# Token-embedding sums in another order, and conv and copies shared out anew, in a one-core vision tower

### What is the reference?

```python
def _L0_tok_ref(x, gamma, beta, W, b):          # 8 images, 64 patches each: 512 tokens of 192
    tokens = _patchify(_shifted_concat(x), 16)  # 16*16*15 = 3840 features a token
    return jnp.einsum('bnd,de->bne', _layernorm(tokens, gamma, beta), W) + b

def _L0_attn_ref(u, W_in, conv_w, conv_b, dt_bias, A_log, D_param, norm_w, W_out):
    zxbcdt = u @ W_in.T
    z, xBC = zxbcdt[..., :D_INNER], zxbcdt[..., D_INNER:D_INNER + CONV_DIM]      # 384, 512
    dt = jax.nn.softplus(zxbcdt[..., D_INNER + CONV_DIM:] + dt_bias)
    xBC = silu(causal_depthwise_conv(xBC, conv_w, taps=4) + conv_b)
    ...
    Y = _ssd(x * dt[..., None], -jnp.exp(A_log) * dt, Bm, Cm, CHUNK)
    y = (Y + x * D_param[:, None]).reshape(b, L, D_INNER) * jax.nn.silu(z)
    y = y * jax.lax.rsqrt(jnp.mean(y * y, axis=-1, keepdims=True) + 1e-05) * norm_w
    return y @ W_out.T

h = _L0_tok_ref(x, ...)
h = h + _L0_attn_ref(_layernorm(h), ...)
h = h + _L0_ffn_ref(_layernorm(h), ...)         # 9 experts, top 1 beside a common one
```

### What does the change do?

Beta's sums are made in sets of one or two chunks at chunks 0, 1, 3, 5 and 7, wide products before narrow ones. The squares' sums of the last chunks go before beta's, and the last chunk's product before gamma's; beta's sums are finished before gamma's, and the product of chunk 0 for tiles 2 and 3 goes behind both. ACT copies both parts of turned `u`. The last conv chunk (n = 3) gets its last tap and its other taps for both halves in one instruction each, behind the other chunks; the Silu table is loaded after the last taps.

```diff
--- before.py
+++ after.py
@@ -58,7 +58,7 @@
 
 
 WARM = 3
-BETAS = {0: (0,), 2: (1, 2), 4: (3, 4), KT - 1: (5, 6, 7)}
+BETAS = {0: (0,), 1: (1,), 3: (2, 3), 5: (4, 5), KT - 1: (6, 7)}
 TB = (1, 2, 5, 6)
 LN1 = ((1, 2), (5, 7))
 LAST = 96
@@ -579,7 +579,8 @@
 
                 act.wait_ge(u_turned, half + 1)
                 cols = HALF[half]
-                act.activation(uT[0:DH, 0, cols], ps[0:DH, LN1[half][0], cols], ACT.Copy).then_inc(uT_ready[half], 1)
+                for k in range(2):
+                    act.activation(uT[0:DH, k, cols], ps[0:DH, LN1[half][k], cols], ACT.Copy).then_inc(uT_ready[half], 1)
 
             first_shift(0)
             for t in range(KT):
@@ -587,10 +588,10 @@
                     first_shift(t + 1)
                 square_pixels(t, 0)
             keep_square_rows(0)
+            act.wait_ge(beta_rows_ready, 1)
+            act.activation(beta_rows[:], ps[:, 7, 0:2 * D], ACT.Copy).then_inc(beta_rows_copied, 1)
             act.wait_ge(gamma_rows_ready, 1)
             act.activation(part[:, 0:D], ps[:, 4, 0:D], ACT.Copy).then_inc(gamma_rows_copied, 1)
-            act.wait_ge(beta_rows_ready, 1)
-            act.activation(beta_rows[:], ps[:, 7, 0:2 * D], ACT.Copy).then_inc(beta_rows_copied, 1)
             act.wait_ge(gamma_sums_ready, 1)
             act.activation(csc[:, 0:D], ps[:, 4, D:2 * D], ACT.Copy).then_inc(csc_ready, 1)
             for t in range(KT):
@@ -604,8 +605,9 @@
             def last_tap(n, half):
 
                 c = (n + 3) % NC4
+                cols = HALF[half] if n < NC4 - 1 else slice(0, TOKENS)
                 act.wait_ge(xbc_ready, half * NC4 + n + 1)
-                act.activation(acc[:, c, HALF[half]], ps[:, c, HALF[half]], ACT.Identity,
+                act.activation(acc[:, c, cols], ps[:, c, cols], ACT.Identity,
                                bias=vec[:, V_CB + c:V_CB + c + 1],
                                scale=vec[:, V_CW + c * TAPS + TAPS - 1:V_CW + c * TAPS + TAPS]
                                ).then_inc(last_tap_ready, 1)
@@ -613,7 +615,7 @@
             def silu_conv(n):
 
                 c = (n + 3) % NC4
-                act.wait_ge(conv_ready, NC4 + n + 1)
+                act.wait_ge(conv_ready, NC4 + n)
                 if c == 3:
                     act.activation(acc[0:DS, c], acc[0:DS, c], ACT.Silu).then_inc(conv_silu_ready, 1)
                     act.activation(Ct[0:DS, :], acc[DS:P, c], ACT.Silu).then_inc(conv_silu_ready, 1)
@@ -624,7 +626,7 @@
                 act.wait_ge(z_ready, c + 1)
                 act.activation(zsT[:, c], ps[:, ZB[c]], ACT.Silu).then_inc(zs_ready, 1)
 
-            for n in range(NC4):
+            for n in range(NC4 - 1):
                 last_tap(n, 0)
             keep_turned(1)
             act.wait_ge(dt_projected, 1)
@@ -635,9 +637,9 @@
             link(act.activation(dta[:], dta[:], ACT.Exp, scale=-1.0))
             act.activation(dta[:], dta[:], ACT.Ln, bias=1.0).then_inc(softplus_ready, 1)
             last_tap(1, 1)
-            fetch_table(ACT.Silu)
             last_tap(2, 1)
             last_tap(3, 1)
+            fetch_table(ACT.Silu)
             for n in range(NC4):
                 silu_conv(n)
 
@@ -795,12 +797,6 @@
                 dve.scalar_tensor_tensor(h[:, i, 0:D], h[:, i, 0:D], rstd[:, i:i + 1], ps[:, 7, 0:D],
                                          ALU.mult, ALU.add).then_inc(h_ready, 1)
 
-            def keep_turned(half):
-
-                dve.wait_ge(u_turned, half + 1)
-                cols = HALF[half]
-                dve.tensor_copy(uT[0:DH, 1, cols], ps[0:DH, LN1[half][1], cols]).then_inc(uT_ready[half], 1)
-
             token_mean(0)
             token_variance(0)
             dve.wait_ge(csc_ready, 1)
@@ -815,7 +811,6 @@
             variances((0, 1))
             normalise((0, 1), 2, u_ready)
             token_mean(1)
-            keep_turned(0)
             token_variance(1)
             centred(2)
             centred(3)
@@ -829,11 +824,12 @@
             def conv(n, half):
 
                 c = (n + 3) % NC4
-                dve.wait_ge(last_tap_ready, half * NC4 + n + 1)
+                cols = HALF[half] if n < NC4 - 1 else slice(0, TOKENS)
+                dve.wait_ge(last_tap_ready, half * (NC4 - 1) + n + 1)
                 for k in range(1, TAPS):
                     w = vec[:, V_CW + c * TAPS + TAPS - 1 - k:V_CW + c * TAPS + TAPS - k]
-                    a3 = acc[:, c, HALF[half]].rearrange("p (b l) -> p b l", l=SEQ)[:, :, k:]
-                    p3 = ps[:, c, HALF[half]].rearrange("p (b l) -> p b l", l=SEQ)[:, :, 0:SEQ - k]
+                    a3 = acc[:, c, cols].rearrange("p (b l) -> p b l", l=SEQ)[:, :, k:]
+                    p3 = ps[:, c, cols].rearrange("p (b l) -> p b l", l=SEQ)[:, :, 0:SEQ - k]
                     ins = dve.scalar_tensor_tensor(a3, p3, w, a3, ALU.mult, ALU.add)
                     if k < TAPS - 1:
                         link(ins)
@@ -843,14 +839,12 @@
             conv(0, 0)
             normalise((2, 3), 4, u_ready)
             conv(1, 0)
-            keep_turned(1)
             conv(2, 0)
 
             dve.wait_ge(dt_turned, 1)
             dtb = vec[:, V_DTB:V_DTB + NH].unsqueeze(1).to_broadcast([P, TILES, NH])
             dt_rows = ps[:, 4, P:2 * P].rearrange("p (t n) -> p t n", n=QW)[:, :, 0:NH]
             dve.tensor_tensor(dtx[:], dt_rows, dtb, ALU.add).then_inc(dt_biased, 1)
-            conv(3, 0)
             conv(0, 1)
             dve.wait_ge(softplus_ready, 1)
             dve.wait_ge(a_ready, 1)
@@ -1110,12 +1104,15 @@
             def beta_sums(chunks):
                 for t in chunks:
                     pe.wait_ge(wtok_loaded[t], weights_landed(t))
-                    n = seen_rows(t)
-                    for s, wide in slot_pairs(t):
-                        c = V_BETA + s * KT + t
-                        last = quad(betas_done[0], n_beta, wide, 7, slice(0, wide * D),
-                                    vec[0:n, c:c + (wide - 1) * KT + 1:KT], wtok[0:n, t, s:s + wide])
-                        betas_done[0] += 1
+                for size in (2, 1):
+                    for t in chunks:
+                        n = seen_rows(t)
+                        for s, wide in slot_pairs(t):
+                            if wide == size:
+                                c = V_BETA + s * KT + t
+                                last = quad(betas_done[0], n_beta, wide, 7, slice(0, wide * D),
+                                            vec[0:n, c:c + (wide - 1) * KT + 1:KT], wtok[0:n, t, s:s + wide])
+                                betas_done[0] += 1
                 return last
 
             def gamma_sums(chunks):
@@ -1170,21 +1167,20 @@
                 if t == QUADS:
                     gamma_sums(range(QUADS))
                     square_sums(range(QUADS), 0)
+            square_sums(range(QUADS, KT), 0).then_inc(square_rows_ready, 1)
             beta_sums(BETAS[KT - 1]).then_inc(beta_rows_ready, 1)
-            square_sums(range(QUADS, KT), 0).then_inc(square_rows_ready, 1)
+            project(KT - 1, (0, 1)).then_inc(projected, 1)
             gamma_sums(range(QUADS, KT)).then_inc(gamma_rows_ready, 1)
-            project(KT - 1, (0, 1)).then_inc(projected, 1)
             token_squares(0)
+            pe.wait_ge(beta_rows_copied, 1)
+            mm(ps[:, 7, 0:D], ones[0:1], vec[0:1, V_TOKB:V_TOKB + D], start=True, stop=False)
             pe.wait_ge(gamma_rows_copied, 1)
             mm(ps[:, 4, D:2 * D], mean[:], part[:, 0:D], start=True, stop=True).then_inc(gamma_sums_ready, 1)
-            project(0, (2, 3))
-            pe.wait_ge(beta_rows_copied, 1)
-            mm(ps[:, 7, 0:D], ones[0:1], vec[0:1, V_TOKB:V_TOKB + D], start=True, stop=False)
             pe.wait_ge(pick_ready, 3 * QUADS)
             for k in range(2):
                 last = mm(ps[:, 7, 0:D], pick[:, k], beta_rows[:, k * D:(k + 1) * D], start=False, stop=(k == 1))
             last.then_inc(beta_sums_ready, 1)
-            for t in range(1, QUADS):
+            for t in range(QUADS):
                 project(t, (2, 3))
             square_sums(range(QUADS), 1)
             for t in range(QUADS, KT - 1):
@@ -1207,7 +1203,7 @@
 
                 c = (n + 3) % NC4
                 cols = HALF[half]
-                if half:
+                if half and n < NC4 - 1:
                     pe.wait_ge(conv_ready, n + 1)
                 for k in range(2):
                     last = mm(ps[:, c, cols], win[:, k, XC0 + c * P:XC0 + (c + 1) * P], uT[0:DH, k, cols],
@@ -1319,7 +1315,7 @@
                     last = mm(ps[b * SEQ:(b + 1) * SEQ, 3, i * SEQ:(i + 1) * SEQ], acc[0:DS, 3, t], Ct[0:DS, t],
                               start=True, stop=True, skip_group_check=True, tile_position=(0, b * SEQ))
             last.then_inc(cb_ready, 1)
-            pe.wait_ge(conv_ready, NC4 + 2)
+            pe.wait_ge(conv_ready, NC4 + 1)
             pe.wait_ge(dt_biased, 1)
             segments(0)
             segments(1)
```

### What did one profiled run look like?

The page is one execution under the profiler, slowest core; times in us unless marked ns, Lnnn a source line. Parts: engine busy times, 40 slices in busy tenths (PEclk is TensorE's granted clock), DMA queues, the critical chain, the costliest instruction groups (busy, mean ns, idle before and its releaser), DMA issues.

```text
span 128.6 us, 2478 instructions
## 1 busy us (share of the span) xinstructions
PE 116.2 (90%) x902; PEld 93.1 (72%) x902; DVE 67.0 (52%) x230; ACT 50.9 (40%) x133; POOL 39.8 (31%) x66
## 2 busy tenths in 40 slices
PE   5938999999998999988988999999999999999930
PEld 2314456887976776877775657999999999999930
DVE  1099991460998995587661767638233033111130
ACT  4144432721543999733023583003713522541300
POOL 7200000220296180002420006772556653433050
PEclk9999999999999999999999999999999999999998
DMA  3999999999999999998003000488463311100010
GB/s 60 355 404 397 324 315 267 247 283 293 304 326 311 283 281 304 312 314 217 3 5 122 0 0 26 103 91 147 139 90 51 59 25 31 47 7 0 4 34 20
DMA packets 13287, 21.23 MB, mean 165 GB/s; under 512 B 1752, under 2 KB 9290, under 8 KB 13274
## 3 DMA queue, kind: packets, MB, share of 16 engines
q1 hardware_dynamic: 11978, 18.95, 49.7%
q0 software_dynamic: 1152, 1.93, 9.3%
q10 hardware_dynamic: 144, 0.17, 0.9%
HBM read 19.51 MB, written 1.97 MB: 167 GB/s over the span
## 4 chain that ended last, share of the span: by engine, by line
PE 59%; DVE 20%; ACT 8%; DMA 5%; issue 2%; POOL 1%; SPq 1%; POOLq 0%; DVEq 0%
PE ps L1412 12%; PE ps L1399 8%; DVE arena L761 8%; PE ps L1382 6%; PE ps L1149 6%; PE ps L1403 5%; DMA arena<-wtok_dram 5%; PE ps L1363 4%; DVE arena L837 4%; PE ps L1103 3%; PE ps L1371 2%; PE ps L1311 2%; PE ps L1358 1%; DVE arena L899 1%; DVE arena L874 1%
## 5 line engine op out<-in xcount | busy, mean ns | idle before, releaser
L694 ACT ACTIVATE arena<-ps,b 128x128 f32<-128x128 f32 x48 | 13.2, 375 | 28.0 <-PE ps L1403 28.0
L451 POOL TENSOR_TENSOR rstd<-var,minus_half 128x2 f32<-128x2 f32 x8 | 5.5, 697 | 45.4 <-DVE var L783 24.5
L1412 PE MATMUL ps<-w,arena 128*128 128x192 f32 x96 | 17.0, 328 | 0.0
L1072 DVE SCALAR_TENSOR_TENSOR arena<-ps,arena 128x192 f32<-128x192 f32 x8 | 3.3, 418 | 25.3 <-PE ps L1412 21.0
L1149 PE MATMUL ps<-arena 128*128 128x193 f32 (+1 forms) x64 | 13.5, 343 | 2.8 <-DVE arena L761 2.8
L1412 PEld LDWEIGHTS ps<-w,arena 128*128 128x128 f32 x96 | 15.4, 190 | 0.2
L1149 PEld LDWEIGHTS ps<-arena 128*128 128x128 f32 (+1 forms) x64 | 10.2, 189 | 7.3 <-DVE arena L761 5.7
L761 DVE SCALAR_TENSOR_TENSOR arena<-arena,vec 128x192 f32<-128x192 f32 (+1 forms) x31 | 12.5, 418 | 1.6 <-ACT arena L564 0.7
L511 POOL DMA_INDIRECT out<-arena,tok_w x8 | 8.0, 1005 | 16.0 <-DVE arena L1072 15.2
L1399 PE MATMUL ps<-xr,w1a 128*128 128x128 f32 x96 | 12.0, 275 | 0.0
L496 POOL DMA_INDIRECT arena<-expert_rows,tok_u x8 | 7.9, 981 | 13.2 <-DVE tok_u L999 11.1
(11 more groups left out here) (183 smaller groups left out, 183.9 us busy)
## 6 DMA issues: line engine op xcount, KB each, us to landing
w<-w_dram SPq DMA_DIRECT2D x9, 576.0 KB, 12.6
w1a<-w1a_dram SPq DMA_DIRECT2D x9, 384.0 KB, 11.6
arena<-wtok_dram SPq DMA_DIRECT2D x7, 480.0 KB, 7.4
w1b<-w1b_dram SPq DMA_DIRECT2D x18, 96.0 KB, 11.9
arena<-xT_dram SPq DMA_DIRECT2D x6, 256.0 KB, 8.9
win<-win_dram SPq DMA_DIRECT2D x1, 676.5 KB, 11.2
token_base<-h SPq DMA_DIRECT2D x4, 96.5 KB, 3.5
expert_rows<-u SPq DMA_DIRECT2D x1, 384.0 KB, 2.6
```

What stands on the lines that cost most here:

```text
L694: last = act.activation(hT[:, j % 2, f * P:(f + 1) * P], ps[:, l1_bank(j, f), l1_cols(f)], ACT.Gelu, bias=bias[:, f:f + 1])
L1412: last = mm(ps[:, 4 + j % 2, 0:D], hT[:, j % 2, f * P:(f + 1) * P], w2[:, expert(j), f], start=(f == 0), stop=(f == FC - 1))
```

### How long did it take before?

| what | value |
|---|---|
| median of 3 runs | 130.02 us (129.99 to 130.15) |
| profiled execution: its time / the span in the trace | 130.69 us / 128.6 us |
| PE, DVE, ACT, POOL busy | 116.2, 67.0, 50.9, 39.8 us |
| mean granted clock of TensorE | 0.996 of full |
| chain that ended last | PE 59%, DVE 20%, ACT 8%, DMA 5% |
| DVE step of the weights, L761, 128x192 | 418 ns each, x31 |
| DVE conv tap, L837, 128x252 | 473 ns each, x24 |
| ACT last tap, L608, 128x256 | 559 ns each, x8 |

### What happened to the run time?

The edit hardly moved the run time (-0.41%).

The changed kernel took 129.59 us (129.49 to 129.64) against 130.02 us before: ratio 0.9959, 95% interval 0.9944 to 0.9973. It is 0.43 us faster, and 129.59 lies in the predicted range. In a second measurement the same kernel took 129.31 us against 130.07 us: 0.9943 (0.9926 to 0.9960).

The account below looks back on a forecast made before the run. PE was taken to bound the token stage and DVE the conv stage, the rest unchanged: 0.1 + 0.2 = 0.3 us less, so 129.7 us, range 129.0 to 130.4.

Parts of the forecast that it names:

- token stage, 0.1 us less: Token stage, PE on the chain: after a shorter last block and a late PE, better packing leaves about 0.1 us less.
- The last block: Last sums of the token stage, 2.47 us before: three of nine beta products move out, 0.3 to 0.5 us less.
- come 0.4 us late to chunk 6: Token stage: products moved forward fill partly used slack, so PE reaches chunk 6 about 0.4 us late.
- the better packing of wide and narrow products, about 0.1 us: Token stage, beta's sums: what remains as gain is better packing of wide and narrow products, about 0.1 us.
- u's second half 0.4 us earlier, the softplus at 43.1: Conv stage: without DVE's 0.41 us copy, u's second half, dt and softplus come about 0.4 us earlier, softplus ending about 43.1.
- 3.0 + 2.1: Conv stage, DVE's taps behind the softplus: six at about 0.50 us, and three over 504 columns at 0.71 us.
- most of what the merged taps save is lost in waiting: Conv stage: DVE now waits for the softplus, losing most of the merged taps' saving; end at 48.6 against 48.84, 0.2 us less.
- the Silu load moves within ACT's time: Conv stage, ACT: the Silu table load moves within ACT's time before the stage's end; no size of its own.
- The other side: Both stages: packing gives nothing, PE stays 0.4 us late at chunk 6, wide taps cost double: 130.4 us; slower had 0.2.

### Why was the prediction right in its direction and wrong in several of its sizes?

**The main cause.** The time fell from 130.02 to 129.59 us by two parts of the change, against a third that took back part of it. With the new token sums alone the kernel took 129.75 us against 130.05; of the 0.38 us that they take off the token stage, 0.28 come from beta's wide products standing before the narrow ones. With ACT copying both parts of u, alone, it took 129.54 against 130.07. The merged taps of the last conv chunk work against both: with these taps by halves again, and all the rest of the change kept, the kernel took 128.92 us, ratio to the kernel before 0.9908 (0.9888 to 0.9929) where the whole change had 0.9959. By the stages of the two traces the merging costs 0.41 us.

**The sum.** The conv stage, from the first turn of u to the first Silu of z, went from 17.86 to 17.54 us. That is -0.52 (copies alone) -0.21 (Silu table behind the last taps, read from the run with these taps by halves against that of the copies alone, which differ besides only in the token stage; not run by itself) +0.41 (merged taps against halves). The token stage, from VectorE's first step for the weights of chunk 1 to the first turn, went from 23.46 to 23.08 us: -0.28 (wide products first) and -0.10 (the other sets and the new order). Together 0.70 us; measured were 0.43 and, in a second measurement, 0.76 us. Why the first is 0.27 us short of the stages stays open; its interval reaches from 0.35 to 0.73 us.

**The step "token stage, 0.1 us less" was too small, by its packing.** Two of its three terms held. The last block, out of which three of nine beta products moved, was to take 0.3 to 0.5 us less: from the first product of chunk 6 to the first turn of u it took 31.05 - 18.35 = 12.70 us instead of 31.64 - 18.49 = 13.15, 0.45 less. PE was to idle more behind chunk 1 and to come 0.4 us late to chunk 6. It waited 0.77 us ahead of chunk 2, where it had not waited, and with beta's products chunk by chunk again it came 0.38 us late. The third term, "the better packing of wide and narrow products, about 0.1 us", was mis-sized: a set of six products takes 1.14 us with its wide ones first instead of 1.45, PE came to chunk 6 only 0.07 us late, and without this order, all the rest of the change kept, the token stage was 0.28 us longer (23.36 against 23.08). Of the three sets of two chunks only the one ahead of chunk 5 counts: behind the one ahead of chunk 3 a wait takes up the difference (0.54 us became 0.23), and the last takes 1.61 us in either order. The Trainium skill, "TensorE: Matmul & The Clock Gate", section "The mechanism", says that matmuls start and end in program order and are not reordered. The two lengths of the same twelve instructions agree with it; they show that their order matters, but by what mechanism no run shows.

**The step "u's second half 0.4 us earlier, the softplus at 43.1" had the right mechanism.** PE's timeline shows dt's projection, first in the changed kernel, then in the one before, where it waited for DVE's copy:

```profile
38.15 0.64 PE L1243 MATMUL ps<-uT,win 96*32 96x128 f32 x16
```

```profile
39.27 0.64 PE L1247 MATMUL ps<-uT,win 96*32 96x128 f32 x16 [0.45 <-DVE uT L802]
```

Counted from the first turn of u, it starts at 38.15 - 31.05 = 7.10 us instead of 39.27 - 31.64 = 7.63, that is 0.53 us earlier, and the softplus ends 11.30 instead of 11.84 us behind that turn. These 0.54 us in place of 0.4 are why the conv stage gained 0.32 and not 0.2 us: the taps behind the softplus took 5.08 us, where 3.0 + 2.1 had been reckoned. ACT makes the two copies in 0.65 us, one behind the other, while DVE's copy before had to wait for three taps of another chunk. With DVE copying again the conv stage was 0.54 us longer, so this step is on the path.

**The step "most of what the merged taps save is lost in waiting" did not go far enough.** They lose more than they save. The saving of work is real: a tap over 504 columns takes 0.75 us (estimated 0.71), two over 252 take 0.98. The Trainium skill, "VectorE: DVE Perf Modes", section "The TRN2 errata", says that the SBUF latency which shows between instructions is paid once by one large tile and each time by many small ones; the trace agrees, by 0.23 us a tap. But 1.5 us of taps of the first half, which could run before the softplus was done, moved behind it. VectorE then waited 0.30 + 0.40 us ahead, and had 5.08 us of taps behind instead of 4.30. With the taps by halves VectorE ended before ACT's own string of taps, table load and Silu did, so of these 0.78 us the stage felt 0.41.

**The step "the Silu load moves within ACT's time" missed a wait.** The step put the load's new place at nothing. With the load ahead of the last taps, as before, VectorE's taps of chunk 2 waited for ACT's last tap of that chunk, which came behind the load; with the copies on ACT and the taps by halves this cost about 0.2 us, which the new place gave back.

**The other side.** The case for 130.4 us needed packing that gives nothing and wide taps of double cost. A wide tap costs 1.5 times a narrow one, and the packing took the lateness at chunk 6 from 0.38 to 0.07 us.

### What carries over to other kernels?

Before two small instructions are merged into one large one, ask what the first of them was filling: work that ran while its engine would have waited anyway costs nothing, and merged it starts with the later half's inputs. Judge a mixed change part by part, each undone alone; this one was 0.43 us faster as a whole (0.76 in a second measurement) and 1.1 us faster without one of its parts. Count a stage from the event that sets its pace: a loss of 0.28 us that the times left in doubt stood out once the token stage was counted from VectorE's step behind the weights' transfer, as it then repeated to 0.01 us. A copy that feeds the head of a serial chain (here u, dt, softplus, decay) belongs on the engine that is idle at that moment, even if two copies there run one behind the other.

### What did the runs show of the hardware?

The same twelve instructions of column-strip products (four wide and two narrow products) took 1.14 us with the wide ones first and 1.45 us in the order wide, wide, narrow, with a granted clock of 1.00 (2.4 GHz) in both; with three wide and three narrow ones, behind eight instructions of another width, the order made no difference (1.61 us both). The table loads of ACT took 1.28 us each, and the next instruction started 0.02 us behind: 43.95 + 1.28 = 45.23, then 45.25 in the changed kernel.
